# One step-size chain for four units and three modulation operations in an eight-core adaLN, Mamba2 and expert kernel

### What does this kernel compute?

```python
mod = (_silu(c) @ wmod).reshape(B, 6, 1, -1)
sa, ca, ga, sb, cb, gb = ...
ga = (2 * (ga >= 0) - 1) * maximum(abs(ga), 0.25)
gb = (2 * (gb >= 0) - 1) * maximum(abs(gb), 0.25)
h = layernorm(x) * (1 + ca) + sa
x = x + ga * attn(h)          # attn: h + mamba2(layernorm(h)), then + mlp(layernorm(.))
h = layernorm(x) * (1 + cb) + sb
x = x + gb * ffn(h)           # 8 experts, top 2 by softmax gate

# inside mamba2
dt = softplus(zxbcdt[..., D_INNER + CONV_DIM:] + dt_bias)   # step size, 4 heads
xBC = silu(conv(xBC))                                       # 4 taps, causal
dA = exp(dt_t * A); h = h * dA + dt_t * x_t * B_t; y = C_t . h + D * x
```

### Which lines change?

`GROUP` goes from 2 to 4: the step sizes of all four units go to one PSUM bank and through one chain, whose operations take 128x32 elements in place of 128x16. Sign and clamp of `gains` are computed by three DVE operations, two of which read PSUM, in place of a copy and four operations. All four lists of `ORDER` are new. The code first:

```diff
@@ -22,7 +22,7 @@
 
 FIRST = (1, 2, 0, 3)
 CONV = (2, 0, 1, 3)
-GROUP = 2
+GROUP = 4
 LN_EPS = 1e-5
 TOPK_EPS = 1e-9
 EULER = 2.718281828459045
@@ -211,7 +209,7 @@
 
         nth = lambda u: FIRST.index(u) + 1
         prefix = [u for u in FIRST if u < PU]
-        assert [FIRST.index(u) for u in prefix] == [0, NU // GROUP] and prefix == [1, 0]
+        assert [FIRST.index(u) for u in prefix] == [0, NU // 2] and prefix == [1, 0]
         cth = lambda u: CONV.index(u) + 1
         group = lambda u: FIRST.index(u) // GROUP
         dchunks = lambda u: chunks(FIRST.index(u))
@@ -875,14 +873,12 @@
                 dve.wait_ge(S["modb_ps"], 1)
                 dve.tensor_copy(sbT[:, :], where["modb"][:, 2 * D:2 * D + 1])
                 ts(cb1T[:, :], where["modb"][:, 2 * D + 1:2 * D + 2], 1.0, None, ALU.add)
-                dve.tensor_copy(gains[:, :], where["modb"][:, 0:2 * D]).then_inc(S["modb_read"], 1)
+                mod = where["modb"][:, 0:2 * D]
+                ts(gsign[:, :], mod, 0.0, 0.5, ALU.is_ge, ALU.subtract).then_inc(S["gain_chain"], 1)
+                dve.wait_ge(S["gain_chain"], 1)
+                stt(gains[:, :], mod, 4.0, gsign[:, :], ALU.mult, ALU.mult).then_inc(S["modb_read"], 1)
                 dve.wait_ge(S["modb_read"], 1)
-                ts(gsign[:, :], gains[:, :], 0.0, 2.0, ALU.is_ge, ALU.mult).then_inc(S["gain_chain"], 1)
-                dve.wait_ge(S["gain_chain"], 1)
-                stt(gains[:, :], gains[:, :], -1.0, gains[:, :], ALU.mult, ALU.max).then_inc(S["gain_chain"], 1)
-                ts(gsign[:, :], gsign[:, :], -1.0, None, ALU.add).then_inc(S["gain_chain"], 1)
-                dve.wait_ge(S["gain_chain"], 3)
-                stt(gains[:, :], gains[:, :], 0.25, gsign[:, :], ALU.max, ALU.mult).then_inc(S["ga_ready"], 1)
+                stt(gains[:, :], gains[:, :], 0.5, gsign[:, :], ALU.max, ALU.mult).then_inc(S["ga_ready"], 1)
 
             def dte(g):
                 dve.wait_ge(S["rows_ready"], 1)
@@ -1225,7 +1221,7 @@
                     tt(behind[:, 3, :], a[:, first, :], a[:, first + 1, :], ALU.add).then_inc(S["behind_pair"], 1)
                     ts(behind[:, 0, :], a[:, first + 1, :], 1.0, None, ALU.mult)
                 else:
-                    pool.wait_ge(S["a_ready"], 2)
+                    pool.wait_ge(S["a_ready"], NU // GROUP)
                     pool.wait_ge(S["behind_pair"], 1)
                     tt(behind[:, 2, :], a[:, second + 1, :], behind[:, 3, :], ALU.add).then_inc(S["behind_ready"], 1)
```

Of the lists, the stretches that come first (the rest is reordered too, with the same steps but for the second chain and three further `warm` matmuls):

```diff
     "tensor": """
-        warm 0 6, moda 0 7, warm 1 4, rowp 0 5, tapw 0 1, n1T 1 4, modb 0 3, n1T 2 6, dtp 1 5, dtp 2 6, convx 2
-        2, convy 2 0, n1T 0 7, convp 2 5, n1T 3 3, convy 0 7, convx 0 1, dtp 0 6, dtp 3 0, convp 0 3, g 2 6,
-        convy 1 2, btm 2 5, convx 1 6, convp 1 3, xtm 2 5, btm 0 7, z 2 0, cum 2 7, seg 0 4, btm 1 5, z 3 7,
-        convx 3 5, suf 0 3, convy 3 2, xtm 0 1, xtm 1 3, seg 1 6, st 0 1, H0 0 0, intra 2 4, inter 2 0, convp 3
-        7, st 1 3, yzT 2 1, seg 2 5, op 2 1, cum 3 2, btm 3 1, xtm 3 0, seg 3 4, g 3 7, n2T 2 1, hid 0 6, hid 1
...
+        moda 0 4, tapw 0 6, rowp 0 1, warm 0 2, warm 1 0, warm 2 0, warm 3 7, n1T 1 0, modb 0 4, n1T 2 6, dtp 1
+        0, convx 2 3, convy 2 2, convp 2 6, n1T 0 4, warm 4 7, n1T 3 1, dtp 2 1, convx 0 4, convy 0 7, convx 1
+        5, dtp 0 4, dtp 3 6, btm 2 3, z 2 6, g 2 3, z 3 0, convp 0 1, xtm 2 2, convy 1 3, convp 1 4, cum 2 6,
+        btm 0 7, seg 0 1, btm 1 4, suf 0 7, convy 3 3, seg 1 6, xtm 0 2, convx 3 5, xtm 1 7, st 0 1, H0 0 4,
+        intra 2 2, inter 2 7, st 1 5, cum 3 4, seg 2 1, yzT 2 7, xtm 3 2, op 2 4, convp 3 3, seg 3 4, btm 3 5,
...
     "scalar": """
-        loads 0, setup 0, rows 0, n1 1, u 1, n1 2, u 2, halo 0, n1 0, ew 0, tap3 2, hi 0, u 0, n1 3, convp 2, u
-        3, tap3 0, xtanh 2, ew 1, hi 1, convp 0, btm 2, tap3 1, convp 1, btm 0, xtanh 0, z 2, ecs 2, btm 1,
-        xtanh 1, z 3, hi 2, dec 0, tap3 3, hi 3, decay 0, hi 4, decay 1, xtanh 3, convp 3, squares 2, yzT 2,
...
+        loads 0, setup 0, n1 1, n1 2, u 1, u 2, hi 0, halo 0, rows 0, n1 0, tap3 2, n1 3, convp 2, u 0, u 3,
+        xtanh 2, tap3 0, btm 2, ew 0, xtanh 0, z 2, convp 0, tap3 1, hi 1, hi 2, convp 1, z 3, ecs 2, btm 0,
+        decay 0, xtanh 1, hi 3, dec 0, btm 1, hi 4, tap3 3, decay 1, hi 5, xtanh 3, ecs 3, squares 2, yzT 2,
...
     "vector": """
-        setup 0, silu 0, statx 1, moda 0, cent 1, statx 2, h 1, cent 2, h 2, statx 0, statx 3, taps 0, cent 0,
-        cent 3, h 0, h 3, dte 0, gains 0, dt 0, dt 1, dt 2, tap 6, dt 3, chosen 0, dt 4, tap 7, dt 5, tap 8, dt
-        6, B 2, dt 7, C 2, dt 8, dte 1, dt 9, tap 0, dt 10, x 2, dt 11, dt 13, gm 2, dt 14, B 0, dt 15, tap 1,
-        dt 16, dt 17, dt 12, dt 18, tap 2, dt 19, tap 3, xdt 2, dt 20, tap 4, dt 21, B 1, dt 22, tap 5, dt 23,
-        dt 24, dt 25, x 0, x 1, z 2, xdep 0, xdep 1, wt 0, tap 9, H0 0, wt 1, z 3, H 1, tap 10, tap 11, yt 2, y
-        2, yz 2, x 3, C 3, B 3, x2 2, n2 2, H 2, gm 3, xdt 3, wt 2, H 3, x4 2, wt 3, yt 3, n4 2, y 3, yz 3, wlo
...
+        setup 0, silu 0, statx 1, moda 0, statx 2, cent 1, h 1, cent 2, h 2, statx 0, cent 0, chosen 0, taps 0,
+        statx 3, h 0, cent 3, h 3, gains 0, tap 6, tap 7, tap 8, C 2, B 2, x 2, tap 0, dte 0, tap 1, dt 0, dt 1,
+        dt 2, tap 2, dt 3, dt 4, dt 5, dt 6, dt 7, gm 2, dt 8, x 0, dt 9, dt 10, dt 11, dt 12, z 2, tap 3, B 0,
+        tap 4, B 1, tap 5, xdt 2, x 1, wt 0, xdep 0, xdep 1, tap 9, tap 10, tap 11, wt 1, H0 0, x 3, H 1, yt 2,
+        y 2, yz 2, z 3, xdt 3, H 2, x2 2, B 3, n2 2, C 3, gm 3, wt 2, H 3, x4 2, wt 3, yt 3, n4 2, y 3, yz 3,
+        wlo 2, lg 2, top 2, comb 2, x2 3, combT 2, n2 3, weigh 0, weigh 1, product 0, product 1, weigh 2, weigh
...
     "gpsimd": """
-        setup 0, rx 1, rx 2, rh 1, rh 2, rx 0, rx 3, Ddiag 0, rh 0, rh 3, rows 0, A 0, m1a 0, behind 0, m1a 1,
-        behind 1, wo 0, xde 0, dw 0, lo 0, lo 1, lo 2, wout 0, Hd 0, m1a 2, m1a 3, xde 1, pick 0, w2m 0, ry 2,
-        Hd 1, lo 3, r2 2, Hd 2, xb 0, xde 2, xb 1, q 2, lo 4, lo 5, r4 2, lull 2, lo 6, ry 3, lo 7, r2 3, add 1,
-        q 3, add 2, lull 1, r4 3, lull 0, lull 3, add 3, add 4, add 5, add 6, add 7, add 9, add 10, add 11, add
...
+        setup 0, rx 1, rx 2, rh 1, rh 2, rx 0, rx 3, rh 0, rh 3, lo 0, w2m 0, A 0, wo 0, rows 0, m1a 0, behind
+        0, m1a 1, xb 0, behind 1, m1a 2, xde 0, dw 0, lo 1, wout 0, Ddiag 0, lo 2, lo 3, xde 1, Hd 0, m1a 3, Hd
+        1, lo 4, lo 5, ry 2, pick 0, xb 1, r2 2, lull 0, q 2, xde 2, Hd 2, lo 6, lo 7, r4 2, ry 3, r2 3, add 1,
+        q 3, r4 3, add 2, lull 2, add 3, add 4, lull 3, add 5, add 6, add 7, add 9, add 10, lull 1, add 11, add
...
```

More of the change, by code:

```diff
@@ L65 @@
[L65 to L69, removed]
@@ L70 @@
-        combB 5 1, combB 6 6, gates 10 7, gates 11 1, values 10 5, values 11 2, values 12 4, values 13 3, gates
-        12 5, values 14 7, bias 2 0, combB 7 6, gates 13 2, end 2 6, gates 14 6, gates 15 4, values 15 2, bias 3
-        0, end 3 7, direct 14 7, direct 15 4
+        moda 0 4, tapw 0 6, rowp 0 1, warm 0 2, warm 1 0, warm 2 0, warm 3 7, n1T 1 0, modb 0 4, n1T 2 6, dtp 1
+        0, convx 2 3, convy 2 2, convp 2 6, n1T 0 4, warm 4 7, n1T 3 1, dtp 2 1, convx 0 4, convy 0 7, convx 1
+        5, dtp 0 4, dtp 3 6, btm 2 3, z 2 6, g 2 3, z 3 0, convp 0 1, xtm 2 2, convy 1 3, convp 1 4, cum 2 6,
@@ new lines @@
+        btm 0 7, seg 0 1, btm 1 4, suf 0 7, convy 3 3, seg 1 6, xtm 0 2, convx 3 5, xtm 1 7, st 0 1, H0 0 4,
+        intra 2 2, inter 2 7, st 1 5, cum 3 4, seg 2 1, yzT 2 7, xtm 3 2, op 2 4, convp 3 3, seg 3 4, btm 3 5,
+        n2T 2 6, g 3 7, hid 0 2, hid 1 0, hid 2 3, hid 3 2, st 2 7, mlp 2 6, inter 3 1, intra 3 3, n4T 2 2, warm
+        5 1, warm 6 0, warm 7 0, logit 2 4, yzT 3 1, gates 0 6, op 3 4, combT 2 3, gates 1 2, values 0 7, combB
+        0 3, combB 1 4, values 1 5, combB 2 0, n2T 3 3, gates 2 1, hid 4 3, values 2 4, values 3 5, hid 5 0, hid
@@ new lines @@
+        6 6, hid 7 4, mlp 3 3, gates 3 4, gates 4 3, values 4 7, values 5 1, combB 3 4, gates 5 0, n4T 3 5,
+        values 6 4, logit 3 3, gates 6 6, values 7 2, values 8 1, values 9 4, combT 3 7, gates 7 3, gates 8 0,
+        combB 4 2, values 10 5, combB 5 6, gates 9 2, combB 6 7, gates 10 3, gates 11 0, gates 12 6, values 11
+        7, combB 7 1, bias 2 2, values 12 4, gates 13 3, values 13 7, gates 14 1, values 14 4, end 2 7, values
+        15 7, gates 15 0, bias 3 4, direct 14 3, end 3 1, direct 15 6
@@ L73 @@
     """,
     "scalar": """
-        loads 0, setup 0, rows 0, n1 1, u 1, n1 2, u 2, halo 0, n1 0, ew 0, tap3 2, hi 0, u 0, n1 3, convp 2, u
-        3, tap3 0, xtanh 2, ew 1, hi 1, convp 0, btm 2, tap3 1, convp 1, btm 0, xtanh 0, z 2, ecs 2, btm 1,
-        xtanh 1, z 3, hi 2, dec 0, tap3 3, hi 3, decay 0, hi 4, decay 1, xtanh 3, convp 3, squares 2, yzT 2,
-        decay 2, ecs 3, btm 3, gelus 1, v 2, hi 5, gelu 0, gelus 0, hi 6, gelu 1, gelu 2, gelu 3, decay 3, hi 7,
```

(17 more changed lines are left out.)

### What did one profiled run look like?

The page is one execution under the profiler, slowest core; times in us unless marked ns, Lnnn a source line. Parts: engine busy times, 40 slices in busy tenths (PEclk is TensorE's granted clock), DMA queues, the critical chain, the costliest instruction groups (busy, mean ns, idle before and its releaser), DMA issues.

```text
span 103.1 us, 1994 instructions; the slowest of 8 cores (102.1 to 103.1 us)
## 1 busy us (share of the span) xinstructions
PE 91.8 (89%) x570; PEld 78.3 (76%) x570; DVE 82.9 (80%) x276; ACT 58.5 (57%) x137; POOL 62.2 (60%) x102
## 2 busy tenths in 40 slices
PE   3467698999999999999969999899999989999990
PEld 1340694878886869966648998798899979999990
DVE  5799999956999997994581679589669989998961
ACT  5101643937666890066669725685937968846600
POOL 5047798640053599999769970832956628588600
DMA  2889897100000000000000000000000000000101
GB/s 60 135 275 269 277 287 285 34 0 0 0 0 0 10 3 0 0 3 0 0 0 6 0 0 0 0 6 0 0 0 0 6 3 0 0 0 0 54 3 51
DMA packets 3742, 4.56 MB, mean 44 GB/s; under 512 B 402, under 2 KB 3091, under 8 KB 3476
## 3 DMA queue, kind: packets, MB, share of 16 engines
q1 hardware_dynamic: 3588, 4.30, 15.1%
q10 hardware_dynamic: 144, 0.13, 0.4%
HBM read 4.17 MB, written 0.26 MB: 43 GB/s over the span
## 4 chain that ended last, share of the span: by engine, by line
PE 63%; DVE 18%; POOL 7%; issue 6%; ACT 4%; DVEq 0%; POOLq 0%
PE bank L234 57%; POOL rstd L1159 3%; DVE stats L811 2%; DVE bank L973 1%; POOL Ddiag L1189 1%; PE bank L331 1%; DVE cv L852 1%; DVE yt L979 1%; DVE cent L827 1%; DVE h L841 1%; PE bank L271 1%; POOL var_e L1156 1%; DVE H L786 1%; DVE mv L816 1%; PE bank L446 1%
## 5 line engine op out<-in xcount | busy, mean ns | idle before, releaser
L1284 POOL TENSOR_TENSOR late<-late,tbc 128x512 f32<-128x512 f32 x12 | 15.5, 1288 | 8.3 <-DVE tbc L1090 7.9
L234 PE MATMUL bank<-w_hi,wexp_hi 128*128 128x256 f32 x64 | 19.0, 297 | 0.0
L234 PE MATMUL bank<-w_lo,wexp_hi 128*128 128x256 f32 x64 | 18.0, 281 | 0.1
L234 PE MATMUL bank<-w_hi,wexp_lo 128*128 128x256 f32 x64 | 17.9, 279 | 0.0
L762 ACT ACTIVATE bank<-bank,b1e_half 128x256 f32<-128x256 f32 x30 | 11.9, 442 | 2.5 <-PE bank L234 2.3
L1075 DVE SCALAR_TENSOR_TENSOR late<-bank,vec,combB 128x256 f32<-128x256 f32 x30 | 12.8, 476 | 0.2 <-issue 0.2
L234 PEld LDWEIGHTS bank<-w_lo,wexp_hi 128*128 128x128 f32 x64 | 12.0, 188 | 0.3 <-DVE w_lo L1016 0.3
L234 PEld LDWEIGHTS bank<-w_hi,wexp_hi 128*128 128x128 f32 x64 | 12.1, 188 | 0.2
L234 PEld LDWEIGHTS bank<-w_hi,wexp_lo 128*128 128x128 f32 x64 | 12.1, 188 | 0.0
L1159 POOL TENSOR_TENSOR rstd<-var_e,minus_half 128x2 f32<-128x2 f32 x14 | 10.0, 714 | 1.2
L852 DVE SCALAR_TENSOR_TENSOR cv<-bank,convh,cv 128x256 f32<-128x256 f32 x24 | 10.4, 474 | 0.1
(11 more groups left out here) (210 smaller groups left out, 244.1 us busy)
## 6 DMA issues: line engine op xcount, KB each, us to landing
late<-in_moe_w1T SPq DMA_DIRECT2D x2, 1024.0 KB, 10.4
xin<-in_xin SPq DMA_DIRECT2D x4, 128.0 KB, 4.2
wp<-in_in_projT SPq DMA_DIRECT2D x1, 322.0 KB, 5.2
wmod<-in_wmod SPq DMA_DIRECT2D x1, 256.0 KB, 7.2
w1m<-in_mlp_w1T SPq DMA_DIRECT2D x1, 256.0 KB, 10.1
w2m<-in_mlp_w2T SPq DMA_DIRECT2D x1, 256.0 KB, 9.9
wmod<-in_wmod ACTq DMA_DIRECT2D x1, 128.0 KB, 2.5
wout<-in_out_projT SPq DMA_DIRECT2D x1, 128.0 KB, 9.7
```

Source lines behind the costliest of these rows:

```text
L234: mm = lambda o, l, r, start, stop: pe.matmul(o, l, r, start=start, stop=stop, skip_group_check=True)
L1284: tt(acc[:, m_, :, :], acc[:, m_, :, :], gg[:, n % RG, :, :], ALU.add).then_inc(S["acc_added"], 1)
```

### What were the times without the change?

| | |
|---|---|
| time, median of 3 runs | 105.17 us (104.93 to 105.53) |
| the profiled execution: time / span of its slowest core | 104.8 us / 103.1 us |
| spans of the eight cores | 102.1 to 103.1 us, granted TensorE clock 1.0 on all |
| TensorE busy | 91.8 us (89%) |
| VectorE (DVE) busy | 82.9 us (80%), 276 instructions |
| GpSimd (POOL) busy | 62.2 us (60%) |
| ScalarE (ACT) busy | 58.5 us (57%) |
| chain that ended last, by engine | PE 63%, DVE 18%, POOL 7%, issue 6%, ACT 4% |

### Faster or slower?

Slower: a run takes 1.3% more time than it did.

The changed kernel takes 106.59 us (median of 4 runs, 106.55 to 106.63) against 105.16 us (104.93 to 105.53): the ratio is 1.013, 95% interval 1.0104 to 1.0156. It is slower by 1.4 us, outside the predicted range.

A forecast was written before the change was run, and what follows sets the result against it. The prediction took TensorE to bound the kernel where the change acts. From 105.17 us it took 0.6 us for idle time filled behind 40 us and 0.5 us for the lists: 104.1 us, range 102.7 to 105.6.

The forecast's parts named there:

- two savings of 0.5 to 0.6 us: On TensorE: 0.6 us of idle time between 40 and 56 us, and 0.5 us from the new lists.
- The order behind H0: Between 40 and 56 us: unit 3's last conv taps run earlier in freed DVE time, saving 0.6 of 1.48 us idle.
- the lists behind 56 us: Their shuffled order may move the time either way by half a microsecond; not in the sum.
- The start: TensorE's 0.63 us idle between 16 and 24 us: Ddiag behind unit 0's statistics, unit 2's conv matmuls earlier, save 0.5 us.
- The DVE saving: On DVE, nearly all ahead of 35 us: one chain and modulation-factor work removed, some 2.5 us, under a saturated TensorE.
- The strongest way to the other side: Single chain makes `a` late, TensorE waits 1 us at unit 2's states, list savings half lost: 105.8 us; slower: chance 0.18.

### Why was the prediction wrong?

The forecast was 104.1 us by two savings of 0.5 to 0.6 us; the kernel took 106.59 us, 1.4 us more than before. The main cause is not the merged chain or the cheaper modulation factors but the new lists, at two places: behind TensorE's step H0 (the product that gives the state at the start of the core's half, at 38 us), where the span grew by 1.06 us on the mean core, and ahead of it, where the slowest core came 0.68 us later.

**The order behind H0 (missed; shown on all eight cores).** The prediction said that freed DVE time would let the last conv taps of unit 3 run ahead of the DVE-led stretch behind 40 us and win 0.6 us, half of TensorE's 1.48 us of idle time between 40 and 56 us. The taps did run first, six operations in a row for 2.83 us. The idle time didn't shrink: from H0 to the router of unit 2 it was 1.56 us in place of 1.48, and that stretch took 24.4 us in place of 23.8. From H0 to the end every core took 66.1 to 66.2 us where it had taken 65.0 to 65.2. With the old order put back from that step on, and all else of the change kept, it was 65.0 to 65.1 us on every core that kept the full clock. So the order and the bank numbers behind H0 cost the 1.06 us; about 0.9 us of it is in time that the profile counts as TensorE busy (60.15 us before, 61.04 after on the slowest core, for the same matmuls), which no reading of idle time finds. The sum also put the lists behind 56 us at nothing, as half a microsecond either way: from the router's start on they cost 0.5 us.

By place, 0.24 us of the 1.06 lie ahead of the first output transposes, 0.30 up to the router, 0.09 up to its transposes and 0.43 behind. In the first of these the trace shows how: DVE copied the first state at 41.94 us in place of 40.04, because the six tap operations stood ahead, and GpSimd's product from it started only at 42.69, because two weight roundings and another product stood ahead on its own list; the conv product of unit 3, which had filled TensorE's time ahead of the transposes, had moved behind them. Which single step makes each part wasn't tried. The wrong step was to price idle time as room for work, without asking whom the moved work stands in front of on its own engine and what else on the list moves with it.

**The start (missed; half of the loss shown in time).** The prediction took 0.5 us off because Ddiag left the chain and unit 2's convolution would fill 0.63 us of idle time. Both happened: the slowest core's transposes of unit 0 no longer held TensorE up. But it read the list's head no further than that. Four warm steps (2.08 us) had been put between a matmul that waits for a DMA and unit 1's transposes, which start 4.75 us behind the start of that matmul on seven of eight cores, at 11.3 to 12.4 us in place of 11.0 to 11.3; and a weight rounding on ScalarE stood ahead of the halo copy, for which TensorE waited 0.80 us. In the profiled execution the mean core made this up and came to H0 at 37.39 us, before at 37.42. The slowest core, on which TensorE ran slow as long as before, didn't: 38.71 us in place of 38.03. With three of the warm steps out and the rounding behind the halo copy, the kernel took 1.0071 of the time before in place of 1.013; the two weren't tried one by one.

**The DVE saving (mis-sized).** "Some 2.5 us in all" took each of 16 operations at its duration of 0.16 us. The count fell by 18 (a chain is 16 operations, 3 of them ahead of the 13 that the list calls dt), DVE's busy time by 0.6 us (82.9 to 82.3), so a quarter of the forecast. The durations, added up one by one, did fall by 2.8 us, from 97.4 to 94.5. But the records of neighbours overlap, and busy time counts an overlap once: the 32 small operations of the two chains lasted 5.96 us and had DVE to themselves for only 3.08 us, since most stood among long ones; the 16 that are left last 3.14 us and have it for 2.22, since each is on twice the elements (the reciprocal went from 0.25 to 0.35 us, the small ones from 0.17 to 0.18 or 0.19) and more of them stand alone. So the chain gave 0.9 us of busy time, the modulation factors 0.5 (1.66 to 1.18 us), and what all other operations cover grew by 0.8.

**The strongest way to the other side (right that the kernel would be slower, wrong why).** The prediction named the single chain: `a` late, TensorE waiting at the states of unit 2, 105.8 us. `a` of unit 2 was late, 31.08 us in place of 29.26, and GpSimd waited for it, but no wait of TensorE for it shows. Its only wait near the states, 0.40 us ahead of H0, is the same on all eight cores. By the times it is for DVE's weighting of unit 1's x, which ended at 38.61 us, 0.10 us ahead of H0, and had waited for transposes that TensorE's own list now has behind a conv product of unit 3:

```profile
37.92 0.69 DVE L944 TENSOR_TENSOR xdep<-bank,dw 128x512 f32<-128x512 f32 x1 [0.18 <-PE bank L329]
```

With `a` as late and the old order behind H0 the rest took its old 65.1 us. With two chains put back into the changed lists `a` came at 26.83 us, the rest took 66.5 us, and the kernel was slower still, 1.0379 of the time before: most of a chain now stood ahead of x of unit 2 on DVE, for which TensorE waited 1.8 us. So the merge doesn't make the loss behind H0; what it is worth by itself wasn't measured.

**What held.** TensorE is saturated from 24 to 36 us (11.98 of 12.00 busy), and the change takes no matmul away.

**What stays open.** With the old order back behind H0 the mean core was 0.5 us faster (103.0 in place of 103.5 us), but the slowest core took 104.0 to 104.9 us, so the measured time didn't fall (1.0136). With the old order back, three warm steps out and the rounding behind the halo copy it was some 0.6% above the kernel before, in two runs. So the start loses more than the two edits repaired; one further cause is seen in a trace, the first centring of unit 1, which the changed list has behind the statistics of unit 2, whose load lands late on some cores. It wasn't tried by itself.

### What carries over to other kernels?

Where a list fixes each engine's order, judge a moved step by what stands behind it on that engine and by the PSUM bank that it frees, not by the idle time that it is to fill: here the taps moved forward, TensorE's idle time stayed at 1.5 us, and the way from H0 to the end took 1.06 us more, most of it in time counted as busy. On many cores, compare the time between the same two steps on all of them: 65.1 against 66.1 us with a scatter of 0.1 us says more than a time that the slowest core sets. Don't price an operation of 0.16 us among long ones at its duration: here 16 of them gave 0.9 us. And keep fillers from the head of an in-order queue: behind a DMA's landing they delayed unit 1 on every core and made TensorE faster on some only.

### What did the runs show of the hardware?

**TensorE is slow at first, for a time that differs from core to core.** The eight matmuls of one conv product of unit 2 took 3.62 us on the slowest core of both kernels, those of unit 3 later 1.89 us, while the profile's granted clock reads 1.00 in both stretches. Before, all eight cores ran that product slow, from 3.24 to 3.62 us. With the warm steps, and TensorE busy almost without a gap from about 7 to 14 us, three of eight cores had the full speed in it; with three of the warm steps out none had (2.46 to 3.62 us). Core 0 of the changed kernel:

```profile
10.02 2.08 PE L232 MATMUL bank<-ones 128*128 128x128 f32 x8
11.89 0.63 PE L269 MATMUL bank<-ident,cent 128*128 128x128 f32 x2
...
13.50 0.42 PE L269 MATMUL bank<-ident,cent 128*128 128x128 f32 x2
...
15.37 1.11 PE L232 MATMUL bank<-um,wp 128*128 128x259 f32 x4 [1.03 <-ACT um L651]
16.32 1.89 PE L232 MATMUL bank<-um,wtap 128*128 128x256 f32 x8
```

The Trainium skill, "TensorE: Matmul & The Clock Gate", Part 1, says that "the default state is throttled, and activity releases the throttle"; the durations here agree, 3.62 against 1.89 us. So the warm matmuls do what they are named for, on some cores: those three took 24.7 to 25.0 us from unit 1's transposes to H0, where core 2, slow all through the conv product, took 26.75. They came to H0 at 36.4 to 37.2 us, and on core 1 the chain that ended last runs over DVE, ScalarE and GpSimd from 5 us until past H0, no longer over TensorE.

**The clock can be taken away again.** On core 4 of the changed kernel TensorE waited 0.83 us for the halo, and then the granted clock fell to 0.50, the 1.2 GHz level, from 18 to 20 us; its conv product took 3.46 us. On core 5 the same came behind a wait of 0.96 us. But the three cores with the full speed waited longer for the halo, 1.03 to 1.11 us, and kept it, so the length of that wait doesn't decide it, and what does isn't shown. The table of stretches of core 4 (us, busy us of TensorE, its weight loads, DVE, ScalarE and GpSimd, then the clock):

```profile
14.00:16.00 2.00, 1.13 (x7) 0.86 (x8) 1.84 (x8) 1.83 (x5) 1.23 (x4) 1.00 0.88 304
16.00:18.00 2.00, 2.00 (x7) 1.65 (x7) 1.86 (x11) 0.72 (x2) 1.47 (x5) 0.67 0.81 294
18.00:20.00 2.00, 2.00 (x6) 1.55 (x6) 1.66 (x4) 1.94 (x5) 1.84 (x4) 0.50 0.26 95
20.00:22.00 2.00, 1.46 (x13) 1.33 (x12) 1.78 (x5) 1.55 (x5) 2.00 (x3) 0.98 0.01 3
```

**DVE and GpSimd slow each other.** In the run with two chains the last modulation factor took 1.51 us on DVE on the slowest core, where it took 0.42 on six others and in the changed kernel. It had started 0.03 us behind a 1.26 us subtraction on GpSimd; on the others GpSimd was at operations on 128x2 elements. DVE and GpSimd of that core:

```profile
18.61 1.51 DVE L882 SCALAR_TENSOR_TENSOR gains<-gains,gsign 128x256 f32<-128x256 f32 x1
```

```profile
18.58 1.26 POOL L1285 TENSOR_TENSOR wexp_lo<-late,wexp_hi 128x512 fp32r<-128x512 f32 x1
```

The Trainium skill, "GPSIMD Engine Reference", section 1 (Specifications), has GpSimd's SBUF interfaces shared with VectorE, with contention for DVE instructions with two SBUF inputs; this operation has two, and the two durations agree. On core 5 of that run DVE came first by 0.12 us: its operation took 0.44 us, and the subtraction 1.45 in place of 1.26. In the changed kernel the subtraction w_lo of unit 3, with two SBUF inputs as well, took 0.66 to 0.69 us on all eight cores beside a 128x512 operation of GpSimd, and 0.42 us before, with GpSimd idle.
